# Weight copies on another engine, a new centre for the squares, one loop instead of two, and half of the arriving sums on another engine

## The edit

Four things are changed. The copies of the new weights into place go from GpSimd to VectorE, which makes them just before it evacuates the last chunk of a phase, as multiply-by-one with an unused sum. In the resident phases the squares are centred on the group's mean of the first two thirds of chunk 0, which one more matmul of TensorE makes (before window 6), instead of each lane's own mean of that part; so the variance comes from the sum of squares and one correction on VectorE, and the chain of five GpSimd operations is left to the arriving phases. TensorE's two nested loops (phases, turns) become one over all turns, which works out phase and turn by division; the arriving mean's matmul goes from before window 24 to before window 25, the counts' from after window 35 to before it. Of the sums of arriving chunks, the odd chunks go to ScalarE, just ahead of the squares that read the same chunk.

```diff
-ARRIVING = Plan(False, 24, 28, NW, 6, 6, 7, (6, 6, 7, 7, 8, 8, 9, 9, 10), 10, 10, 7)
+ARRIVING = Plan(False, 25, 28, NW - 1, 6, 6, 7, (6, 6, 7, 7, 8, 8, 9, 9, 10), 10, 10, 7)
+CENTER, TAKE_CENTER = 6, 1
...
+            def fresh_sum(p, d, n, image, source):
+                act.wait_ge(*source)
...
+                nc.scalar.activation(dump[:, 0:CH], chunk(p, 2 * d + 1), ACT.Identity,
+                                     accum_out=sums[p][:, 2 * d + 1:2 * d + 2]).then_inc(fresh_act, 1)
...
+            def take_center(p, number):
+                dve.wait_ge(center_out, number)
+                nc.vector.tensor_scalar(center[p][:, :], ps[:, MEANS, 2:3], -float(LANE) / (CB * TW * PARTS[0][1]), None,
+                                        ALU.mult).then_inc(centered[p], 1)
...
+            def take_delta(p, number):
+                nc.vector.tensor_scalar(delta[:, :], ps[:, MEANS, 0:1], center[p][:, :], None, ALU.add).then_inc(delta_ready, 1)
+                dve.wait_ge(delta_ready, 2 * number + 1)
+                nc.vector.tensor_scalar(delta2[:, :], ps[:, MEANS, 0:1], center[p][:, :], delta[:, :], ALU.add, ALU.mult).then_inc(delta_ready, 1)
...
+            def switch_weights(n):
+                dve.wait_ge(wnext_ready, WEIGHTS * (n + 1))
+                for half, used, ready in ((1, odd_step, odd_ready), (0, even_step, even_ready)):
+                    for kx in range(KK):
+                        taps = slice(4 * C * kx, 4 * C * (kx + 1))
+                        dve.wait_ge(used, thirds(NW * n - 1, kx))
+                        nc.vector.tensor_scalar(weights[half][:, :, taps], wnext[:, :, taps], 1.0, None, ALU.mult, ALU.add,
+                                                accum_out=spare[:, KK * half + kx:KK * half + kx + 1]).then_inc(ready, 1)
...
                 for i in range(NC):
+                    if i == NC - 1 and (more or q < CYCLE - 1):
+                        switch_weights(n)
                     evacuate(p, i, k)
...
-                        nc.gpsimd.tensor_copy(weights[half][:, :, taps], wnext[:, :, taps]).then_inc(ready, 1)
...
                     if i == plan.pool:
-                        variance(o, n)
+                        if plan.resident:
+                            pool.sem_inc(linked, CHAIN)
+                        else:
+                            variance(o, n)
                         make_scale(o, n)
...
+            def sum_var(n, resident=False):
+                if resident:
+                    pe.wait_ge(totaled, n + 1)
+                else:
+                    pe.wait_ge(linked, CHAIN * (n + 1))
+                nc.tensor.matmul(ps[:, MEANS, 1:2], group_m, (total if resident else svar)[:, :], start=True, stop=True).then_inc(stat_out, 1)
+
+            def sum_center(k, image):
+                pe.wait_ge(banks_free, 2 * NC * k + 2 * SETS + 1)
+                nc.tensor.matmul(ps[:, MEANS, 2:3], group_m, sums[image][:, 0:1], start=True, stop=True).then_inc(center_out, 1)
...
-            with pe.Fori(0, PHASES) as k:
+            with pe.Fori(0, PHASES * TURNS) as turns:
+                k = pe.snap(turns // TURNS)
+                turn = pe.snap(turns % TURNS)
                 place = pe.snap((k + 1) % CYCLE)
-                with pe.Fori(0, TURNS) as turn:
-                    turns = pe.snap(TURNS * k + turn)
...
+                parity = pe.snap(k % 2)
...
+                    if window == CENTER:
+                        with pe.If(turn == 0):
+                            for image in range(2):
+                                with pe.If(parity == image):
+                                    sum_center(k, image)
```

More of the change, by code:

```diff
@@ L81 @@
 RESIDENT = Plan(True, 3, 14, 29, -1, 2, 3, (-1, 0, 1, 2, 3, 4, 5, 6, 7), 8, 9, 4)
-ARRIVING = Plan(False, 24, 28, NW, 6, 6, 7, (6, 6, 7, 7, 8, 8, 9, 9, 10), 10, 10, 7)
-SUMS = {6: {9: (0, (0,)), 10: (0, (1,)), 11: (0, (2, 3))},
-        7: {0: (0, (4, 5)), 1: (0, (6, 7)), 2: (0, (8,)), 3: (0, (9,)), 4: (0, (10,)), 5: (0, (11,)), 7: (1, (0,))},
-        0: {0: (1, (1, 2)), 1: (1, (3, 4)), 2: (1, (5, 6)), 3: (1, (7, 8)), 4: (1, (9, 10)), 5: (1, (11,))}}
+ARRIVING = Plan(False, 25, 28, NW - 1, 6, 6, 7, (6, 6, 7, 7, 8, 8, 9, 9, 10), 10, 10, 7)
+CENTER, TAKE_CENTER = 6, 1
+SUMS = {6: {9: (0, 0), 11: (0, 2)},
+        7: {0: (0, 4), 1: (0, 6), 2: (0, 8), 4: (0, 10), 7: (1, 0)},
+        0: {0: (1, 2), 1: (1, 4), 2: (1, 6), 3: (1, 8), 4: (1, 10)}}
+ALL_SUMMED = 5
 SQUARES = {6: {11: ((0, 0),)},
@@ L121, in build @@
         svar = sb("svar", [P, 1], F32)
+        delta = sb("delta", [P, 1], F32)
+        delta2 = sb("delta2", [P, 1], F32)
+        spare = sb("spare", [P, 2 * KK], F32)
         total = sb("total", [P, 1], F32)
@@ L155, in build @@
         fresh_summed = sem("fresh_summed")
+        fresh_act = sem("fresh_act")
+        center_out = sem("center_out")
+        delta_ready = sem("delta_ready")
         centered = [sem(f"centered{p}") for p in range(2)]
@@ L327, in square, with fresh_by @@
                                      accum_out=squares[p][:, d:d + 1]).then_inc(squared, 1)
+            def fresh_by(p, d, image):
+                return fresh_act, SQ * (2 * image + p) + d + 1
+            def fresh_sum(p, d, n, image, source):
+                act.wait_ge(*source)
+                before = SQ * n + d
+                if not isinstance(before, int) or before:
+                    act.wait_ge(squared, before)
+                nc.scalar.activation(dump[:, 0:CH], chunk(p, 2 * d + 1), ACT.Identity,
+                                     accum_out=sums[p][:, 2 * d + 1:2 * d + 2]).then_inc(fresh_act, 1)
             def normalise(p, c, k, first=False, between=None):
@@ L370, in phase @@
                         if more or buffer == 1 and q == 0:
-                            square(buffer, d, target, L * image, arrived(buffer, 2 * d, image), arrived(buffer, 2 * d + 1, image))
-                        else:
-                            square(buffer, d, target, L * image, evacuated(k if buffer == p else k - 1, 2 * d + 1))
+                            fresh_sum(buffer, d, target, image, arrived(buffer, 2 * d + 1, image))
+                            square(buffer, d, target, L * image, arrived(buffer, 2 * d, image), arrived(buffer, 2 * d + 1, image),
+                                   fresh_by(buffer, d, image))
+                        else:
+                            source = evacuated(k if buffer == p else k - 1, 2 * d + 1)
+                            fresh_sum(buffer, d, target, image, source)
+                            square(buffer, d, target, L * image, source, fresh_by(buffer, d, image))
                     ahead = i + AHEAD
@@ L394, in _ @@
             for d in range(SQ):
-                square(0, d, 0, 0, arrived(0, 2 * d, 0), arrived(0, 2 * d + 1, 0))
+                fresh_sum(0, d, 0, 0, arrived(0, 2 * d + 1, 0))
+                square(0, d, 0, 0, arrived(0, 2 * d, 0), arrived(0, 2 * d + 1, 0), fresh_by(0, d, 0))
             act.wait_ge(zeroed, ZEROED)
@@ L402, in _ @@
             for d in range(2):
-                square(1, d, 1, 0, arrived(1, 2 * d, 0), arrived(1, 2 * d + 1, 0))
+                fresh_sum(1, d, 1, 0, arrived(1, 2 * d + 1, 0))
+                square(1, d, 1, 0, arrived(1, 2 * d, 0), arrived(1, 2 * d + 1, 0), fresh_by(1, d, 0))
             with act.Fori(0, B // 2 - 1) as pair:
@@ L427, in total_squares, with fresh_sum @@
                 nc.vector.tensor_reduce(total[:, :], squares[p][:, :], AX.X, ALU.add).then_inc(totaled, 1)
-            def fresh_sum(p, c, source, number):
+            def fresh_sum(p, c, image, source):
                 dve.wait_ge(*source)
@@ L433, in fresh_sum, with all_summed @@
                 if c == 0:
[L434 to L438, removed]
+                    dve.wait_ge(fresh_summed, NC // 2 * (2 * image + p) + 1)
+                    nc.vector.tensor_scalar(center[p][:, :], sums[p][:, 0:1], -1.0 / CH, None, ALU.mult).then_inc(centered[p], 1)
+            def all_summed(p, image):
+                dve.wait_ge(fresh_summed, NC // 2 * (2 * image + p + 1))
+                dve.wait_ge(fresh_act, NC // 2 * (2 * image + p + 1))
+                sum_lanes(p, NC)
+            def take_center(p, number):
+                dve.wait_ge(center_out, number)
+                nc.vector.tensor_scalar(center[p][:, :], ps[:, MEANS, 2:3], -float(LANE) / (CB * TW * PARTS[0][1]), None,
+                                        ALU.mult).then_inc(centered[p], 1)
             def take_mean(n):
@@ L444, in take_mean, with take_var @@
                 dve.wait_ge(mean_ready, 2 * (n + 1))
-            def take_var(n):
-                dve.wait_ge(stat_out, 3 * n + 2)
-                nc.vector.tensor_scalar(vareps[:, :], ps[:, MEANS, 1:2], EPS, None, ALU.add).then_inc(taken, 1)
+            def take_delta(p, number):
+                nc.vector.tensor_scalar(delta[:, :], ps[:, MEANS, 0:1], center[p][:, :], None, ALU.add).then_inc(delta_ready, 1)
```

(112 more changed lines are left out.)

3 lines of the change are left out of this document (1 added, 2 removed).

## The computation

```python
def _L0_conv_ref(x, W):
    mask = (x >= 0).astype(x.dtype)
    att = mask.reshape(b, cin, kh, h // kh, kw, w // kw).mean(axis=(3, 5))
    att = att.reshape(b, cin, kh * kw)
    att = kh * kw * jax.nn.softmax(att, axis=2) - 1.0
    att = 1.0 + jax.nn.sigmoid(att).reshape(b, cin, kh, kw)
    wmod = W[None, :, :, :, :] * att[:, None, :, :, :]
    ...
    y = jax.vmap(conv_one)(x, wmod)
    return y
...
def _gn(v, G=8, eps=1e-5):
    g = v.reshape(B_, G, C_ // G, H_, W_)
    m = jnp.mean(g, axis=(2, 3, 4), keepdims=True)
    s = jnp.var(g, axis=(2, 3, 4), keepdims=True)
    return ((g - m) / jnp.sqrt(s + eps)).reshape(v.shape)
...
x = x + _L0_conv_ref(_gn(x), L0_conv_W)
```

## Baseline

| | |
|---|---|
| median of three runs | 4395.8 us (4382.85 to 4399.79) |
| profiled execution | 4390.06 us, span 4387.4 us |
| TensorE busy | 3483.2 us, 79% of the span |
| VectorE, ScalarE, GpSimd busy | 73%, 72%, 73% |
| DMA packets' share of 16 engines | 76.6% |
| TensorE idle before its main matmuls | 742.0 us |
| of that, waiting for a ring DMA | 328.4 us |
| of that, waiting for the weight copies | 182.4 us |

### Profiler output for the unedited kernel

How to read it: one execution, slowest core, us unless ns; L and a number is a source line. 1 busy time by engine, 2 the same in 40 slices (tenths; PEclk the granted TensorE clock), 3 DMA queues, 4 the chain that set the end, 5 groups by cost and what they waited for, 6 DMA issues and landing times.

```text
span 4387.4 us, 260047 instructions
## 1 busy us (share of the span) xinstructions
PE 3483.2 (79%) x111208; PEld 1794.8 (41%) x111208; DVE 3197.6 (73%) x5105; ACT 3152.2 (72%) x2326; POOL 3188.4 (73%) x2191
## 2 busy tenths in 40 slices
PE   4788778887788867888678886688866988769886
PEld 2444334443344433444334443344433444334443
DVE  8777677776777757777577775877757777577777
ACT  6788558885588855888557885688746887478874
POOL 4788657886578865888558885688856888568884
PEclk9999889998999998999889998899998999889999
DMA  7567986669866798677986779866797667977777
GB/s 258 136 166 169 304 276 145 163 164 313 265 153 163 165 321 254 150 170 169 323 247 150 165 179 326 240 155 161 185 328 224 159 165 191 331 206 168 168 191 237
DMA packets 307733, 921.44 MB, mean 210 GB/s; under 512 B 49184, under 2 KB 61600, under 8 KB 307488
## 3 DMA queue, kind: packets, MB, share of 16 engines
q1 hardware_dynamic: 307488, 919.39, 76.6%
HBM read 154.75 MB, written 150.99 MB: 70 GB/s over the span
## 4 chain that ended last, share of the span: by engine, by line
PE 33%; issue 21%; SPq 17%; DVE 13%; POOL 9%; DMA 6%; ACT 1%; DVEq 0%; POOLq 0%; ACTq 0%
PE ps L667 32%; DMA ring<-stage 6%; DVE over L456 6%; DVE image L418 5%; POOL stage L613 5%; SPq L250 4%; SPq L219 3%; SPq L251 3%; SPq L226 3%; SPq L232 2%; POOL normed L607 1%; DVE sums L432 1%; SPq L237 1%; SPq L253 1%; PE ps L693 0%
## 5 line engine op out<-in xcount | busy, mean ns | idle before, releaser
L667 PE MATMUL ps<-ring,weights 64*32 64x512 f16 x110688 | 3403.8, 393 | 742.0 <-DMA ring<-stage 328.4
L613 POOL TENSOR_TENSOR stage<-normed,stage 128x1536 f16<-128x1536 f32 x768 | 2320.3, 3033 | 516.1 <-ACT stage L345 471.8
L667 PEld LDWEIGHTS ps<-ring,weights 64*32 64x32 f16 x110688 | 1714.2, 93 | 2337.3 <-issue 1611.5
L418 DVE SCALAR_TENSOR_TENSOR image<-ps,image 128x1024 f32<-128x1024 f32 (+1 forms) x1536 | 1433.5, 955 | 791.4 <-PE ps L667 776.1
L345 ACT ACTIVATE stage<-image,shift,scale 128x1536 f16<-128x1536 f32 x768 | 1288.8, 1681 | 415.2 <-DMA ring<-stage 411.6
L456 DVE TENSOR_SCALAR_CACHE_REDUCE over<-image,mean 128x2048 uint8<-128x2048 f32 x585 | 1370.9, 2343 | 11.5 <-DVE negmean L443 3.6
L326 ACT ACTIVATE dump<-image,center 128x3072 bf16<-128x3072 f32 x392 | 1111.9, 2836 | 85.0 <-DVE center L438 38.9
L333 ACT ACTIVATE normed<-image,shift,scale 128x1536 f32<-128x1536 f32 x448 | 746.3, 1666 | 584.1 <-POOL stage L613 374.4
L607 POOL TENSOR_SCALAR normed<-image,scale,shift 128x1536 f32<-128x1536 f32 x320 | 521.2, 1629 | 27.8 <-issue 27.7
L432 DVE TENSOR_REDUCE sums<-image 128x1 f32<-128x1536 f32 x205 | 351.9, 1747 | 20.2 <-issue 20.2
L600 POOL COPY weights<-wnext 128x128 f16<-128x128 f16 x384 | 105.1, 292 | 134.4 <-PE ps L667 124.7
(11 more groups left out here) (38 smaller groups left out, 546.9 us busy)
## 6 DMA issues: line engine op xcount, KB each, us to landing
ring<-stage SPq DMA_DIRECT2D x768, 386.0 KB, 4.6
ring<-stage SPq DMA_DIRECT2D x768, 289.5 KB, 4.0
image<-x_dram SPq DMA_DIRECT2D x192, 768.0 KB, 8.5
out_dram<-image SPq DMA_DIRECT2D x192, 768.0 KB, 8.6
ring<-stage SPq DMA_DIRECT2D x768, 96.5 KB, 3.4
ring<-stage SPq DMA_DIRECT2D x256, 24.1 KB, 3.9
ring<-zero_dram SPq DMA_DIRECT2D x128, 24.1 KB, 2.3
dense<-dense_dram SPq DMA_DIRECT2D x1, 384.0 KB, 3.2
```

The costliest lines, as they stand in the source:

```text
L418: nc.vector.scalar_tensor_tensor(out=rows, in0=ps[:, bank + first:bank + end, :].rearrange("p j x -> p (j x)"), scalar=1.0 / WSCALE, in1=rows,
L613: nc.gpsimd.tensor_tensor(staged(1, c), by_third(normed[c % 2][:, :]), staged(0, c), ALU.subtract).then_inc(low_done, 1)
L667: yield nc.tensor.matmul(ps[32 * quad:32 * quad + 32, bank, :].rearrange("p (b w) -> p b w", w=TW), weights[half][HALF * half:HALF * half ...
```

## A guess before measuring

TensorE was taken to bound the resident phases; savings of 11 us per pair made 88 us over eight pairs, 80 kept for ring DMAs, with arriving phases at zero: 4315 us, range 4245 to 4395.

## On the chip

The kernel now needs 3.3% less time.

The changed kernel takes 4245.7 us (median of four runs, 4243.9 to 4250.6) against 4393.3 us before: a ratio of 0.967, 95% interval 0.965 to 0.969, or 148 us less.

What follows compares the result with a forecast made beforehand.

Steps and rivals of the forecast that it cites:

- Pace of the resident phases: Resident phases: TensorE sets the pace, busy 52.56 of 59.78 us; the change acts on three of its gaps.
- The switch: Weight switch on TensorE, resident phases: VectorE's copies follow the matmuls at once, taking 1.2 us off a 2.14 us gap.
- the loop's restart: TensorE at the weight switch: the part of the gap that stays, 0.81 us at an ordinary turn boundary.
- The hold-up of the last evacuation: VectorE's even-half copies delay the last evacuation some 2 us; TensorE should mostly not feel it, needing those banks a chunk later.
- The variance: Resident phases: TensorE's 1.18 us wait for GpSimd's chain goes; the new centre matmul costs about 0.38 us.
- The loop: TensorE's single loop: saves one loop end per phase but pays divisions in every turn; taken as even.
- The arriving phases: Sums move from VectorE to ScalarE, about 10 us; earlier counts gain what the later mean takes back; counted zero.
- The total: Whole kernel: about 2.0 us in each of five resident phases, 1 us in the sixth; 88 us, 80 kept.

## Looking back

### Why the prediction was right, and where its sum was not

**The main cause.** The kernel became faster because VectorE, idle at the switch of weights, copies them as TensorE finishes with each third, while GpSimd was in a 3 us subtraction for the next image at that moment. With the copies put back on GpSimd alone the kernel took 4355.3 us instead of 4245.7: 110 us, the largest part of the gain of 148 us. Next come the branches (conditional code) for the statistics' matmuls on TensorE, moved away from the ends of a turn (42 us when put back, net of an arriving mean that then comes earlier), the resident variance taken off GpSimd's chain (25 us), and the single loop itself (13 us). Half of the arriving sums on ScalarE cost 19 us. Undone one at a time these add up to 171 us, not 148, as they overlap: at a switch between two resident phases TensorE idles 2.12 us in the kernel before and 0.14 us in the changed one, but 2.20 us with the copies alone put back and 1.04 us with the branches alone put back, so each of the two is enough to hold it. The new matmul for the centre, 0.3 us in every phase, was not undone.

**Pace of the resident phases: right.** Of the eight phases q = 0 to 7 of a pair of images, 1 to 6 are resident; in 7 and 0 an image is arriving. The prediction said that TensorE sets the pace of the resident ones, so that a gap taken away there shortens the phase. The phases q = 2 to 5 went from 58.3 to 53.3 us with TensorE busy 51.3, and its idle time in q = 1 to 5 from 6.84 to 2.37 us.

**The switch: right for the copies, wrong in what stays.** It was to give 1.2 us of a gap of 2.14, as 0.8 us were thought to remain for the loop's restart. With the copies on VectorE and the branches at the turn's ends 1.04 us do remain in q = 2 to 5; but as the branches moved too, the gap went from 2.12 to 0.14 us. Put back alone, the copies lengthen those phases by 2.7 us: 2.1 us of gap, and in a third of the phases a granted clock whose mean falls from 1.00 to 0.97, with TensorE busy 53.0 instead of 51.3 us in one of them. The step left out that, in the runs, the clock fell behind some of the longer gaps. The hold-up of the last evacuation, about 2 us, cost TensorE nearly nothing, as was said: 0.1 us before the mean's matmul.

**The variance: right.** A wait of about 1 us was to go, and it did; put back, it lengthens the phases q = 2 to 5 by 1.0 us and the kernel by 25 us.

**The loop: the step that failed.** The prediction took it as even, one loop end less against divisions in every turn. The gaps at the second and third turn fell from 0.79 and 1.03 us to 0.14 and 0.17. Nesting and division mattered little: with the loops nested again these gaps stayed at 0.17 and 0.18 us, and a phase took 0.4 us more. With the single loop kept but the two statistics' branches put back at the first window and behind the last the gaps returned, 0.78 and 1.14 us, and a phase of q = 2 to 5 took 2.0 us more: as much as the whole gain that was forecast for it. A phase is 36 windows in three turns of 12. The diff moves the arriving mean from window 24, the first of a turn, to 25, and the counts from behind the last window to before it; the prediction had read these moves as a matter of the arriving phases alone.

**The arriving phases: counted as zero, in truth a loss of 7.7 us per pair, some 62 us.** The change puts the matmul for the arriving image's mean one window later and the one for its counts one earlier. The later mean does not take back "about as much" as the earlier counts give, but more: the counts, the scale and the next chunks hang on it in series, while the sum it needs had been ready for 14 us. With both matmuls at their old places the two phases are 4.7 us shorter together, although the gaps at the turns are back; with the mean alone two windows earlier they are 6.6 us shorter, and the kernel takes 4217.6 us. The sums on ScalarE account for 1.8 us of the two phases: with them back on VectorE these are that much shorter. If the parts add up, some 1.2 us are left open. Where the time shows is known in part: TensorE's busy time in the two phases rose by 1.7 and 1.4 us, its idle time by the rest; why it is busy longer was not tested. Part of the loss may be work of the DMA engines handed from q = 6, which became 3.3 us shorter, to q = 7, where their share is 0.97: with the weights back on GpSimd q = 6 was 2.8 us longer and q = 7 2.3 us shorter. That was not tested by itself.

**The total.** A gain of about 2 us in each resident phase was really 5 where nothing else disturbs, no loss in the arriving phases was really 62 us, 5.6 us more went before the first phase (with the sums back on VectorE it starts 5.7 us earlier), and the errors partly cancel: 81 us were forecast, 148 measured. That the time, 4245.7 us, still lies in the range, 0.7 us above its low edge, is luck.

### What to carry to other kernels

A short copy between two stages belongs on the engine that is idle when the stage ends, whatever it costs there: 0.29 us on either engine here, but some 1.7 us of waiting behind a long instruction on one. Conditional code in a loop on TensorE's queue cost nothing visible here in the body, between matmuls, and 0.6 to 1.0 us a time at the loop's ends. And when an operation is moved by one place for one reason, follow what hangs on it in series in every stage: the two matmuls that left a turn's ends spared some 2 us in each resident phase and lost 4.7 us in the two arriving ones together.

### What the runs showed of the hardware

A loop's end on TensorE with two divisions and no further branch at it shows as a gap of 0.14 to 0.17 us; the same loop with conditional code at its first and behind its last window as 0.78 to 1.14 us. By the kernel's text two conditions come back at the second turn's start and three each at the third's and at the phase's; the gaps there grew by 0.64, 0.97 and 0.90 us in the resident phases, from which 0.3 us a condition is an estimate. In the body, conditional code leaves no gap in the timeline, where 400 matmuls in a row are merged in one line across such places. The Trainium skill, "Advanced Engine Details and Errata", section Control Flow Timing, gives about 0.1 us for a compare-and-branch. By that figure two or three of them would be 0.2 to 0.3 us, an estimate below what was measured; a condition of the kernel may be more than one instruction, and no run here times one alone.

VectorE's own loop, over pairs of images, ends between the last phase of a pair (q = 7) and the first of the next (q = 0). Timeline of VectorE there and of TensorE, in the changed kernel:

```profile
1645.82 0.69 DVE L444 SCALAR_TENSOR_TENSOR image<-ps,image 128x512 f32<-128x512 f32 x1
...
1655.76 1.22 DVE L444 SCALAR_TENSOR_TENSOR image<-ps,image 128x1024 f32<-128x1024 f32 x1 [9.25 <-issue]
...
1657.05 0.59 PE L739 MATMUL ps<-sums,const 128*128 128x1 f32 x2 [5.21 <-DVE image L444]
```

VectorE is idle for 9.25 us with nothing to wait for that the profile shows, and TensorE waits 5.21 us behind it for the new centre's input; so it is, with 9.3 to 9.9 us, at five of the loop's six returns. The Trainium skill, "Runtime: NRT & Kernel Launch", section Instruction fetch mechanics, says that a taken branch to a page of instructions that isn't at hand stalls until it is fetched; the row would fit that, but no run isolates it. With the sums back on VectorE no such gap is shown there, and with the weights back on GpSimd TensorE's wait stands at a later window while the phase is as long (84.6 against 84.9 us), so this stall alone is not what made q = 0 longer. In the kernel before, TensorE stood still near that place too, for 4.2 to 4.6 us at each of the six returns, behind 3.1 to 3.5 us of such idle time on VectorE and two of its sums; so most of this wait is not new.
